# Cross attention with its sums in four blocks and six exponential tiles, and a finish that runs the next group's front half among this group's running sums

## The diff under test

In cross attention the sums of the 13 tiles are made in four blocks, of 4, 4, 2 and 3 tiles, behind steps 4, 8, 10 and 12 (before: six blocks, of 2, 2, 2, 2, 2 and 3, behind steps 2, 4, 6, 8, 10 and 12). Six exponential tiles are held, not four. The items of the next batch that stood behind the blocks of steps 2 and 6 now stand ahead, at step 3 and 7 (even) or 5 and earlier (odd); `rest` is moved to steps 1 and 5 in even batches. VectorE's means and variances stay behind steps 2 and 6.

In the finish the front half of group x+1 is put among the half sums of group x, and the experts of group x-1 too. The late half gets tiles of its own (`m0`, `mT`), half sums, front and experts get other PSUM banks, and the normalisation of the late half its own semaphores. Most of the experts' up results go to a single bank, `UP`, and their first down results to `DOWN`. Some weights move to a scope that ends earlier.

```diff
     RING, SCORE, SUM = 4, 0, 7
-    HELD = 4
-    SUMS_AFTER = {2: (0, 1), 4: (2, 3), 6: (4, 5), 8: (6, 7), 10: (8, 9), 12: (10, 11, 12)}
+    HELD = 6
+    SUMS_AFTER = {4: (0, 1, 2, 3), 8: (4, 5, 6, 7), 10: (8, 9), 12: (10, 11, 12)}
...
             if ahead1:
                 at = iter(score)
-                for j in (0, 1, 2, 4, 6, 8, 10) if i % 2 else (0, 2, 4, 6, 8, 9, 10):
+                for j in (0, 1, 2, 4, 5, 6, 8, 9, 10) if i % 2 else (0, 2, 3, 4, 6, 7, 8, 9, 10):
                     before[j].append(next(at))
-                    if j in (2, 4, 6, 8, 10):
+                    if j in (4, 8, 10):
                         behind[j].append(next(at))
-                before[3] += rest[:1]
-                before[7] += rest[1:]
+                before[3 if i % 2 else 1] += rest[:1]
+                before[7 if i % 2 else 5] += rest[1:]
...
-        def held(i, tile):
-            return (tile + 2 * (i % 2)) % HELD
+        def held(x, tile):
+
+            return 2 * ((x * (PAIRS + 1) + tile // 2) % (HELD // 2)) + tile % 2
+
+        def sums_before(x, j):
+
+            t = min(j, TJ - 1) // 2 - HELD // 2
+            return x * TJ + 2 * t + 2 if t >= 0 else (x - 1) * TJ + min(2 * (t + PAIRS + 1) + 2, TJ)
...
-                            act.wait_ge(summed, x * TJ + (3 if j < 2 else 2 * (j // 2) + 2 if j < TJ - 1 else TJ))
+                            if sums_before(x, j) > 0:
+                                act.wait_ge(summed, sums_before(x, j))
...
-        OPENING = several("proj", GT) + [("keep",)] + T1 + T2
-        late = lambda e: [("late", e)]
-        BODY = [("moments", 0)] + late(6) + [("apply", 0)] + late(7) + [("turn", 0), ("logits",)] + several("hid", FT) + late(8) + [("mlp",)]
-        BODY += [("moments", 1)] + several("proj", GT) + [("apply", 1), ("keep",), ("turn", 1), ("next",)]
-        BODY += several("qkvz", GT) + up(0, 1) + [("prev",)] + up(2, 3)
-        BODY += halves(0, 1) + up(4, 5) + halves(1, 2) + up(6, 7) + halves(2, 3) + down(0) + halves(3, 4) + up(8, 9) + halves(4, 5) + down(1)
-        BODY += halves(5, 6) + up(10, 11) + halves(6, 7) + down(2) + halves(7, 8) + [("y",)] + up(12, 13) + [("turn", 2)]
-        BODY += down(3) + [("lin",), ("moments", 2)] + up(14, 15) + down(4) + [("apply", 2)] + up(16, 17)
-        BODY += [("turn", 3), ("low",)] + down(5)
-        TAIL = late(6) + late(7) + [("logits",)] + late(8) + up(0, 1, 2, 3)
+        up = lambda *ns: [("up", -1, n) for n in ns]
+        down = lambda e: [("down", -1, e)]
+        this = lambda kind, *arg: [(kind, 0) + arg]
+        then = lambda kind, *arg: [(kind, 1) + arg]
+        halves = lambda n: [("sum", 0, n, h) for h in range(2)]
+        T1 = [("t1", 0, q, q) for q in range(3)]
+        T2 = [("t2", 0, q, q + 3) for q in range(5)]
+        several = lambda kind, *ns: [(kind, 1, n) for n in ns]
+        FRONT = several("proj", *range(GT)) + then("keep") + T1 + T2 + then("moments", 0) + then("power", 0) + then("added") + then("apply", 0)
+        FRONT += then("turn", 0) + several("hid", *range(FT)) + then("mlp") + then("moments", 1) + then("power", 1) + then("apply", 1)
+        FRONT += then("turn", 1) + then("next") + several("qkvz", *range(GT))
+        gate = [("gate", -1)]
+        FIRST = this("prev") + halves(0) + several("proj", 0, 1) + halves(1) + several("proj", 2, 3) + halves(2) + then("keep") + then("moments", 0)
+        FIRST += then("added") + halves(3) + then("power", 0) + then("apply", 0) + halves(4) + then("turn", 0) + several("hid", 0, 1)
+        FIRST += halves(5) + several("hid", 2, 3) + halves(6) + then("mlp") + halves(7) + this("y") + then("moments", 1) + this("turn", 2)
+        FIRST += then("power", 1) + this("lin") + then("apply", 1) + then("turn", 1) + this("moments", 2) + this("power", 2)
+        FIRST += several("qkvz", *range(GT)) + this("apply", 2) + then("next") + this("turn", 3) + this("low")
+        BODY = this("prev") + [("logits", -1)] + halves(0) + then("proj", 0) + up(0) + halves(1) + then("proj", 1) + gate + up(1)
+        BODY += halves(2) + then("added") + then("proj", 2) + up(2) + halves(3) + then("proj", 3) + up(3)
+        BODY += halves(4) + then("keep") + then("moments", 0) + up(4) + down(0) + up(5) + halves(5) + then("power", 0) + up(6) + down(1) + then("apply", 0) + up(7)
+        BODY += halves(6) + up(8) + down(2) + up(9) + halves(7) + then("turn", 0) + down(3) + several("hid", 0, 1) + this("y") + down(4)
+        BODY += several("hid", 2, 3) + this("turn", 2) + up(10) + then("mlp") + up(11) + this("lin") + then("moments", 1) + then("power", 1)
+        BODY += up(12) + down(5) + then("apply", 1) + up(13) + this("moments", 2) + this("power", 2) + then("turn", 1) + down(6) + up(14)
+        BODY += several("qkvz", 0, 1) + up(15) + this("apply", 2) + several("qkvz", 2, 3) + then("next") + this("turn", 3) + down(7) + this("low")
+        BODY += up(16, 17) + down(8)
+        TAIL = [("logits", -1)] + up(0, 1) + gate + up(2, 3)
         TAIL += [s for e in range(NX) for s in down(e) + up(*range(2 * e + 4, min(2 * e + 6, 2 * NX)))]
         EXPERTS = ("up", "down", "logits")
-        AHEAD = ("proj", "keep")
 
         def program():
 
-            for step in OPENING:
-                yield step[0], 0, None, step[1:]
+            for kind, at, *arg in FRONT:
+                yield kind, 0, arg
             for x in range(GROUPS):
-                for kind, *arg in BODY:
-                    if kind == "late":
-                        if x >= 2:
-                            yield "down", None, x - 2, arg
-                    elif kind in AHEAD:
-                        if x < GROUPS - 1:
-                            yield kind, x + 1, None, arg
-                    elif kind not in EXPERTS or x:
-                        yield kind, x, x - 1, arg
-            for kind, *arg in TAIL:
-                if kind == "late":
-                    yield "down", None, GROUPS - 2, arg
-                else:
-                    yield kind, None, GROUPS - 1, arg
+                for kind, at, *arg in BODY if x else FIRST:
+                    if 0 <= x + at < GROUPS:
+                        yield kind, x + at, arg
+            for kind, at, *arg in TAIL:
+                yield kind, GROUPS - 1, arg
+
+        def up_bank(y, n):
+            return UP if n % 2 or (n < 10 and y < GROUPS - 1) else HALVES + 1
+
+        def down_bank(y, e):
+            return HALVES if e % 2 == 0 and (e > 2 or y == GROUPS - 1) else DOWN
+
+        def turn_bank(done):
+            return (UP, DOWN, HALVES, HALVES + 1)[done % 4]
...
-                            tt(n0[:, :, :], o1[:, :, :], o2[:, :, :], ALU.add).then_inc(norm_ready, 1)
+                            if x:
+                                dve.wait_ge(late_turned, x * 2)
+                            else:
+                                dve.wait_ge(inverse.scaled, B)
+                            tt(m0[:, :, :], o1[:, :, :], o2[:, :, :], ALU.add).then_inc(late_ready, 1)
...
-                                pe.wait_ge(hid_ready, (x - 1) * FT + FT)
+                                pe.wait_ge(qkvz_ready, x * GT)
...
                         elif kind == "up":
-                            if n >= 2:
-                                pe.wait_ge(up_ready, y * 2 * NX + (n - 1))
-                            if n == 0 and y == 0:
-                                pe.wait_ge(w_placed, 8)
                             if n == 0:
+                                pe.wait_ge(logits_shifted, y + 1)
                                 pe.wait_ge(high_ready, y + 1)
                                 pe.wait_ge(low_ready, y + 1)
+                            elif up_bank(y, n) == up_bank(y, n - 1):
+                                pe.wait_ge(up_ready, y * 2 * NX + n)
+                            elif n >= 2:
+                                pe.wait_ge(up_ready, y * 2 * NX + (n - 1))
+                            if up_bank(y, n) != UP:
+                                pe.wait_ge(sums_read, min(y + 2, GROUPS) * 4 * GT)
                             for part in range(2):
-                                last = nc.tensor.matmul(ps[:, n % 2, :], w["t1T"][:, n, :], hT_parts[:, part, :], start=(part == 0), stop=(part == 1))
+                                last = nc.tensor.matmul(ps[:, up_bank(y, n), :], w["t1T"][:, n, :], hT_parts[:, y % 2, part, :], start=(part == 0), stop=(part == 1))
                             last.then_inc(up_filled, 1)
...
                         elif kind == "down":
                             pe.wait_ge(up_ready, y * 2 * NX + (2 * n + 2))
-                            pe.wait_ge(acc_done, y * NX + (n + 1))
-                            if y == 0 and n == 0:
-                                pe.wait_ge(w_placed, 8)
+                            alone = n == 0 or down_bank(y, n) == down_bank(y, n - 1)
+                            pe.wait_ge(acc_done, y * NX + (n + 2 if alone else n + 1))
+                            if down_bank(y, n) != DOWN:
```

(126 more changed lines are left out.)

48 lines of the change are left out of this document (24 added, 24 removed).

## What the kernel has to compute

```python
x = layernorm(x)                                    # 32 batches x 64 tokens x 128 channels
x = ln1(x); x = x + mha(x, x, causal)               # 16 heads of 32, then a gelu MLP
x = ln2(x); x = x + mha(x, ctx_512)                 # 1601 context rows of 64 a batch: softmax(q k^T) v, li1, gelu MLP
# gated running sums, 16 heads of 8
W  = cumsum(k v^T);  O1 = q W;   E = x[1:] - O1[:-1]
WE = cumsum(k2 E^T); O2 = q2 WE; x = x + (O1 + O2) @ Wp
# experts on h = layernorm(x): one shared and eight routed
x = x + silu(h w1s) w2s + sum_e gate_e * (silu(h w1_e) w2_e)
```

## The kernel as it stood

| what | value |
|---|---|
| median of 3 runs | 1613.53 us (1612.11 to 1614.77) |
| the profiled execution's own time, and its span | 1614.86 us, 1613.1 us |
| TensorE busy | 1432.4 us (89%) |
| VectorE busy | 1062.5 us (66%) |
| ScalarE busy | 726.4 us (45%) |
| GpSimd busy | 562.7 us (35%) |
| 500 to 1200 us (cross attention): TensorE / VectorE / ScalarE busy | 691.66 / 450.19 / 370.23 us |
| 1300 to 1613 us (finish): TensorE / VectorE busy | 259.23 / 199.35 us |

### Profiler output for the unedited kernel

How to read it: one execution, slowest core, us unless ns; L and a number is a source line. 1 busy time by engine, 2 the same in 40 slices (tenths; PEclk the granted TensorE clock), 3 DMA queues, 4 the chain that set the end, 5 groups by cost and what they waited for, 6 DMA issues and landing times. The chain is left out here.

```text
span 1613.1 us, 26195 instructions
## 1 busy us (share of the span) xinstructions
PE 1432.4 (89%) x10361; PEld 694.8 (43%) x10361; DVE 1062.5 (66%) x2094; ACT 726.4 (45%) x872; POOL 562.7 (35%) x449
## 2 busy tenths in 40 slices
PE   4687776598999999999999999999999885989798
PEld 3455445233333333333333333333333452566557
DVE  8667878677866666566566576576565047577574
ACT  1445543244455555555555555545554321333334
POOL 5213216233564434434434335335342023314130
PEclk9989888699999999999999999999999897999999
DMA  7000000031021121022022021121120000000000
GB/s 127 1 1 1 0 0 22 29 79 44 25 54 36 33 54 46 23 55 51 18 55 50 25 55 44 29 51 44 29 50 8 21 8 7 1 1 14 7 1 14
DMA packets 75780, 48.84 MB, mean 30 GB/s; under 512 B 39432, under 2 KB 66704, under 8 KB 75664
## 3 DMA queue, kind: packets, MB, share of 16 engines
q1 hardware_dynamic: 73776, 47.23, 12.2%
q10 hardware_dynamic: 1888, 0.01, 0.1%
HBM read 30.04 MB, written 1.18 MB: 19 GB/s over the span
## 5 line engine op out<-in xcount | busy, mean ns | idle before, releaser
L1426 ACT ACTIVATE cross_expd<-banks 128x1024 f32<-128x1024 f32 x384 | 386.7, 1023 | 411.5 <-PE banks L1494 409.8
L1511 PE MATMUL banks<-cross_expd,keys 128*64 128x512 f32 (+1 forms) x1664 | 399.5, 603 | 6.8 <-ACT cross_expd L1426 1.0
L1494 PE MATMUL banks<-ahead_q,ahead_ctx_T 64*128 64x512 f16 x3072 | 388.2, 378 | 4.0 <-DMA ahead_q<-ahead_max_rows 2.0
L1106 DVE TENSOR_REDUCE ahead_part_max<-banks 128x1 f32<-128x512 f32 x256 | 175.7, 686 | 195.2 <-PE banks L1053 194.0
L1494 PEld LDWEIGHTS banks<-ahead_q,ahead_ctx_T 64*128 64x128 f16 x3072 | 152.7, 94 | 154.0 <-DMA ahead_q<-ahead_max_rows 27.5
L1511 PEld LDWEIGHTS banks<-cross_expd,keys 128*64 128x64 f32 (+1 forms) x1664 | 106.8, 136 | 184.7 <-issue 151.1
L1107 DVE TENSOR_REDUCE ahead_part_max<-banks 128x1 f32<-128x512 f32 x256 | 174.1, 680 | 0.0
L957 POOL TENSOR_TENSOR keys<-keys,context_mean 128x832 f32<-128x832 f32 x32 | 50.6, 1581 | 343.7 <-DVE context_mean L990 343.6
L1053 PE MATMUL banks<-ahead_ctx_T,ahead_q 64*128 64x512 f16 (+1 forms) x1024 | 151.6, 331 | 15.8 <-DVE ahead_part_max L1107 11.2
L966 POOL TENSOR_TENSOR context_rstd<-context_var,minus_half 128x13 f32<-128x13 f32 x32 | 77.7, 2427 | 171.9 <-DVE context_var L996 171.8
L1053 PEld LDWEIGHTS banks<-ahead_ctx_T,ahead_q 64*128 64x128 f16 x1024 | 42.6, 94 | 209.7 <-DVE ahead_part_max L1107 102.3
(11 more groups left out here) (255 smaller groups left out, 2011.4 us busy)
## 6 DMA issues: line engine op xcount, KB each, us to landing
ahead_q<-keys SPq DMA_DIRECT2D x120, 128.0 KB, 2.4
keys<-in_ctx SPq DMA_DIRECT2D x32, 384.0 KB
keys<-inverse_rows SPq DMA_DIRECT2D x64, 128.0 KB, 3.0
prep_x<-in_x SPq DMA_DIRECT2D x4, 256.0 KB, 4.3
li_a<-in_L_xattn_a_li_w SPq DMA_DIRECT2D x4, 256.0 KB, 4.2
ahead_q<-ahead_max_rows SPq DMA_DIRECT2D x64, 2.0 KB
attended<-in_L_ffn_expert_w SPq DMA_DIRECT2D x1, 1024.0 KB, 6.9
inverse_den<-attended SPq DMA_DIRECT2D x64, 2.0 KB, 2.0
```

What stands on the lines that cost most here:

```text
L1106: reduce(part_max[:, k, 0:1], bank, AX.X, ALU.max).then_inc(done, 1)
L1426: act.activation(expd[:, e:e + 2, 512 * (j % 2):512 * (j % 2) + 512], two, ACT.Exp, scale=SCORE_SCALE / QUERY_SCALE).then_inc(exp_done, 1)
L1494: last = nc.tensor.matmul(ps[:, SCORE + 2 * k + r, :], ctx_T[rows, slot_of(i), at:at + P], q[rows, slot_of(i), 512 * half:512 * half + 512 ...
L1511: last = nc.tensor.matmul(ps[CY * half:CY * half + CY, SUM, :], ctx_n[0:m, slot_of(i), j, :], expd[0:m, k, 512 * half:512 * half + 512], s ...
```

## A guess before measuring

TensorE was taken to bound cross attention and most of the finish, a serial chain each group's front. 1613.5 - 14 (blocks) + 36 (waits) - 17 (finish) = 1618.5 us, predicted as 1619, with 1586 to 1642 at 8 in 10.

## Timing with the edit

New time over old: 1.0167, so slower.

The changed kernel takes 1641.26 us (median of 4 runs, 1635.32 to 1644.9) against 1612.82 us before on the same chip: a ratio of 1.0167, 95% interval 1.014 to 1.0193. It is slower by some 28 us.

A forecast was written before the change was run, and what follows sets the result against it.

The forecast's parts named there:

- the sign: Whole kernel: slower than before, at a chance of 0.55; faster 0.37, the same 0.08.
- The waits: Cross attention, even batches: TensorE waits 1.2 us behind VectorE's means and again behind its variances; fifteen batches lose 36 us.
- The blocks: Cross attention: two blocks of sums fewer in each of 32 batches, about 0.22 us a block, save 14 us.
- The finish: Finish: fronts of groups 1 to 3 get sums to run among, group 0's sums get company; saves 17 us in all.

## Looking back

### Why the prediction was right on the sign, and where it was wrong

**The main cause.** The changed kernel is 28 us slower because in every batch with new queries TensorE waits for a PSUM bank of the ring: two long items now follow each other with no block of sums between, and VectorE computes the means (or the variances) between them. Over the stretch of 30 batches TensorE's waits for VectorE's maxima went from 6.6 to 41.1 us. With only the changed cross attention the kernel took 1643.25 us (before 1613.22); with only the places of means and variances moved to where a block of four sums covers them, the changed kernel took 1606.2 us.

The waits by releaser over the 30 batches, first before, then changed:

```profile
PE banks L1053 <- DVE ahead_part_max L1107: 6.6, 17, 0.7
```

```profile
PE banks L1055 <- DVE ahead_part_max L1108: 34.2, 31, 1.9
PE banks L1055 <- DVE ahead_part_max L1112: 4.7, 14, 1.1
...
PE banks L1055 <- DVE ahead_part_max L1109: 2.2, 4, 0.9
```

The even batches are those that form new queries. In a usual one of the changed kernel, TensorE and then VectorE (line 1055 puts an item, two matmuls into two of the ring's three banks; lines 1108 and 1109 reduce it; line 990 is the means):

```profile
885.62 1.04 PE L1503 MATMUL banks<-ahead_q,ahead_ctx_T 64*128 64x512 f16 x8
886.50 0.38 PE L1055 MATMUL banks<-ahead_ctx_T,ahead_q 64*128 64x512 f16 x2
886.71 1.03 PE L1503 MATMUL banks<-ahead_q,ahead_ctx_T 64*128 64x512 f16 x8
887.78 0.39 PE L1055 MATMUL banks<-ahead_ctx_T,ahead_q 64*128 64x512 f16 x2
888.00 1.03 PE L1503 MATMUL banks<-ahead_q,ahead_ctx_T 64*128 64x512 f16 x8
890.10 0.39 PE L1055 MATMUL banks<-ahead_ctx_T,ahead_q 64*128 64x512 f16 x2 [1.07 <-DVE ahead_part_max L1108]
```

```profile
886.43 0.69 DVE L1332 TENSOR_TENSOR keys<-banks,keys 128x512 f16<-128x512 f32 x1 [1.08 <-ACT keys L1411]
887.04 0.68 DVE L1108 TENSOR_REDUCE ahead_part_max<-banks 128x1 f32<-128x512 f32 x1
...
888.24 1.01 DVE L990 TENSOR_REDUCE context_total<-keys 128x13 f32<-128x832 f32 x1
...
889.37 0.68 DVE L1108 TENSOR_REDUCE ahead_part_max<-banks 128x1 f32<-128x512 f32 x1
```

The item at 890.10 goes out 0.05 us after the first reduction of the item at 887.78 has ended, and that reduction stood behind the means.

**The range: luck.** The forecast was 1619 us, with a range from 1586 to 1642. The measured 1641.26 us is 22 us above the forecast and 0.7 us inside the range, and two of its four runs (1642.53 and 1644.9 us) lie outside. The waits were forecast well; what the change would gain was put 23 us too high, 8 us in the blocks and 15 us in the finish.

**The waits: right.** The forecast had two waits of 1.2 us in each of fifteen even batches, 36 us, with odd batches spared. The trace has 34.5 us more in all. In a usual even batch the waits are 1.07, 0.28 and 1.07 us. In four of the thirteen in steady state the means wait 0.39 to 0.76 us for their context rows, and the first wait is 1.55 to 1.93 us. The wait of 0.28 us, where one item follows another with no VectorE job between, was not foreseen. That the sum comes so close is in part chance: the waits come in fourteen even batches, where they add 37.0 us, and the odd batches lost 2.6 us of waits that they had before the change.

**The blocks: sized too high.** Two blocks fewer in a batch were to save 14 us. The stretch grew by 28.8 us with 34.5 us more of waits, so everything else gave back 5.7 us. A block does cost what was forecast: sixteen sum matmuls show 3.65 us and eight 1.94, so a block of eight carries 2 x 1.94 - 3.65 = 0.23 us besides its matmuls. The missing 8 us were lost where the profile draws no idle time. The scores of a step are drawn 1.04 us long, but where nothing holds TensorE the next matmul starts 0.88 us after them (885.62 to 886.50), so each wait costs some 0.16 us more than it shows. There are 49 such waits now and 17 before; 32 times 0.16 us are 5.1 us. And the item at 887.78 comes 1.28 us after the one at 886.50, where a step that nothing holds takes 1.09 us (885.62 to 886.71): VectorE first makes its copy of the new queries (line 1332), and only then reduces the item at 886.50. That is 0.19 us in fourteen batches, 2.7 us. Both together are an estimate from these rows, 7.8 us, and no run tried them alone. The first part fits the run in which only the means were moved behind a block: the item that here comes 2.10 us after its scores comes 0.97 us after them there, and the period of the even batches fell by that 1.13 us. Where items follow at every step, as in the odd batches, they come 1.18 and 1.20 us apart (843.75, 844.93 and 846.13), since VectorE's two reductions of an item take 1.20 us; this shows no idle time either.

On the block's own cost the Trainium skill, "TensorEngine Tiling (Array Packing)", section "Key Properties", states that changing the tiling mode drains TensorE. The trace agrees as far as it goes: scores run as 64*128 tiles, sums as 128*64 ones, and the 0.23 us come once for each block.

**The finish: wrong.** The forecast had 17 us from fronts (the first half of a group's work) that run among the sums of the group ahead. With the finish alone changed the kernel took 1611.4 us, 1.8 us less. The step that failed is the term of 17 us: it counted the idle time that three fronts give back, and nothing for what the last group, which has no front to run beside it, would lose. The first came back nearly whole, and the last group gave most of it away. The timeline of TensorE shows where each group's sums begin (the matmuls with `prev`). With the finish of before behind the changed cross attention, which starts at 1307.6 and ends at 1637.2 us:

```profile
1350.88 1.12 PE L1915 MATMUL banks<-keys,prev 128*128 128x512 f32 x2 [0.78 <-DVE keys L1753]
...
1418.62 1.12 PE L1915 MATMUL banks<-keys,prev 128*128 128x512 f32 x2
...
1490.37 1.13 PE L1915 MATMUL banks<-keys,prev 128*128 128x512 f32 x2
...
1562.52 1.13 PE L1915 MATMUL banks<-keys,prev 128*128 128x512 f32 x2
```

And with the changed finish, 1309.0 to 1633.6 us:

```profile
1353.62 1.12 PE L1957 MATMUL banks<-keys,prev 128*128 128x512 f32 x2 [0.79 <-DVE keys L1774]
...
1412.08 1.10 PE L1957 MATMUL banks<-keys,prev 128*128 128x512 f32 x2 [0.96 <-ACT fin_nT L1861]
...
1480.59 1.02 PE L1957 MATMUL banks<-keys,prev 128*128 128x512 f32 x2
...
1549.03 1.02 PE L1957 MATMUL banks<-keys,prev 128*128 128x512 f32 x2
```

From the first to the fourth it is 211.6 us in the old finish and 195.4 in the new: 16 us gained. But from the fourth to the end it is 74.7 us in the old and 84.6 in the new, 9.9 given back, and the first group starts 1.3 us later. A second pair of traces agrees: from the kernel before to the one with the finish alone changed, the first stretch went from 212.6 to 197.3 us and the second from 74.7 to 83.6. About 1.7 us of the 9.9 are work that used to lie ahead of that point (the router logits and two up steps; the down steps behind it are the same in number). Most of the rest is one place. TensorE in the last group of the changed kernel:

```profile
1558.07 0.59 PE L2000 MATMUL banks<-fin_hT_parts,t1T 128*128 128x512 f16 x2
1562.34 3.75 PE L1971 MATMUL banks<-keys,upto 128*128 128x512 f32 x4 [3.68 <-DVE keys L1793]
```

VectorE makes the experts' gates between the second and the third pair of half sums. In the other groups projection matmuls and slack cover that; the last has no next front. TensorE waits 3.68 us, and the four sum matmuls behind the wait take 3.75 us instead of 1.88. The window around them shows a granted clock of 0.50, which is 1.2 of 2.4 GHz, after a wait in which TensorE did nothing (0.95 in the 13 us before that window):

```profile
1562.00:1567.00 5.00, 4.66 (x7) 2.07 (x8) 3.83 (x7) 0.01 (x1) 0.76 (x1) 0.50 0.00 0
```

So in the last group, with no next front to fill the time, a chain that is covered elsewhere becomes bare.

The 5 us that are left of 16 less 9.9 and 1.3 are more than the 1.8 us between the medians. One execution differs from another by as much: the same old finish took 334.8 us in the kernel before and 329.6 us behind the changed cross attention. So the size of the finish's gain is known from the medians only.

### What to carry to other kernels

A block of work on the bounding engine, though it costs a switch, may be the time in which a slower in-order engine catches up; before two blocks are merged, list what the other engine does between them, and move its unrelated jobs to where the new, longer block stands. Where a step on one engine (1.09 us) is a little shorter than its consumer's work on it (1.20 us), items placed one step after another cost some of what a saved switch brings (0.23 us here), and the profile draws no idle time for it: read the times from start to start. A difference of 10 us between two single traces is no result when one piece of unchanged code differs by 5 us between executions; time the half alone.

### What the runs showed of the hardware

In the last group one small VectorE operation took ten times its usual time. VectorE, then GpSimd, in the changed kernel:

```profile
1558.23 0.17 DVE L1821 TENSOR_SCALAR fin_rank<-fin_shifted_l 128x32 f32<-128x32 f32 x1
1558.43 1.94 DVE L1822 TENSOR_TENSOR fin_rank<-fin_rank,iota_down 128x32 f32<-128x32 f32 x1
1560.40 0.19 DVE L1823 TENSOR_REDUCE fin_best<-fin_rank 128x4 f32<-128x32 f32 x1
```

```profile
1558.37 1.95 POOL L1714 TENSOR_TENSOR keys<-keys,ahead_ctx_T 128x1024 f32<-128x1024 f32 x1 [0.82 <-DVE ahead_ctx_T L1801]
```

The operation on 32 elements a row takes 0.19 us in the other groups; here it began 0.06 us after GpSimd's and ended 0.05 us after it. It was so in the kernel with the finish alone changed too (1.94 us). A reduction, with one input, that ran beside GpSimd's operation of 1555.61 kept its usual 1.22 us. The Trainium skill, "SBUF — State Buffer", section "Who interferes with whom", states that a VectorE instruction with two SBUF inputs contends with a GpSimd instruction that reads SBUF, and that the pair of ports they share is an exclusive lock. The trace agrees with its 1.94 us, and with two more cases: an addition of 512 elements a row with two SBUF inputs (line 1740) took 0.64 us alone, and 1.26 and 1.08 us where GpSimd's operation on `fin_x` had begun first and still ran for 0.71 and 0.53 us. Both times it ended 0.55 us after GpSimd's. The 1.75 us that the small operation lost are about half of the 3.68 us of TensorE's wait.
